# The last norm's residual in four pieces during the slot loop, and ScalarE's first row copies among the last shared sums

**Trace summary.** One profiled execution on the slowest core, in us unless ns is written; L12 is line 12 of the kernel. 1 busy time (PEld: TensorE's weight loads), 2 busy tenths in 40 slices (PEclk: granted clock), 3 DMA queues, 4 the chain that ended last, 5 costly groups with the idle time before them and its releaser, 6 DMA issues. The chain is left out here.

```text
span 1493.1 us, 28615 instructions
## 1 busy us (share of the span) xinstructions
PE 1440.4 (96%) x10069; PEld 1268.5 (85%) x10069; DVE 1002.8 (67%) x2376; ACT 840.2 (56%) x1973; POOL 538.4 (36%) x559
## 2 busy tenths in 40 slices
PE   5999997999999999999999999999999998999997
PEld 4899997898999999999999999999988776777775
DVE  4577765787687687687777777777776794332226
ACT  5778875665466466566566556566555412454335
POOL 2122311332233233233233233233233505777763
PEclk8999999999999999999999999999999999999999
DMA  3000000000000000000000000000000753333336
GB/s 116 9 28 12 24 30 22 8 15 8 8 15 9 8 15 8 8 15 8 8 15 8 8 15 8 8 15 8 1 5 1 187 135 120 103 103 103 102 117 252
DMA packets 47818, 63.04 MB, mean 42 GB/s; under 512 B 13232, under 2 KB 34560, under 8 KB 47552
## 3 DMA queue, kind: packets, MB, share of 16 engines
q1 hardware_dynamic: 40096, 40.49, 8.8%
q0 software_dynamic: 7584, 20.72, 4.4%
HBM read 44.54 MB, written 16.65 MB: 41 GB/s over the span
## 5 line engine op out<-in xcount | busy, mean ns | idle before, releaser
L1176 POOL TENSOR_TENSOR a_prob<-a_prob,a_inv 128x256 f32<-128x256 f32 (+6 forms) x224 | 282.5, 1268 | 564.1 <-DVE a_inv L1150 563.7
L1068 ACT ACTIVATE a_pthi<-psum 128x512 fp32r<-128x512 f32 (+3 forms) x384 | 180.1, 491 | 204.2 <-PE psum L1032 204.0
L1114 DVE TENSOR_TENSOR a_ptlo<-psum,a_pthi 128x512 fp32r<-128x512 f32 (+3 forms) x384 | 204.2, 550 | 51.8 <-ACT a_pthi L1068 50.9
L1095 ACT ACTIVATE a_prob<-psum,a_nmx 128x256 f32<-128x256 f32 (+6 forms) x224 | 177.9, 795 | 54.4 <-DVE a_nmx L1145 32.7
L1145 DVE TENSOR_REDUCE a_nmx<-psum 128x1 f32<-128x1024 f32 (+7 forms) x256 | 191.2, 753 | 9.0 <-ACT a_prob L1095 0.5
L1032 PE MATMUL psum<-ident,a_prob 128*128 128x128 f32 x1120 | 153.8, 274 | 2.9 <-ACT a_prob L1095 2.4
L1032 PEld LDWEIGHTS psum<-ident,a_prob 128*128 128x128 f32 x1120 | 129.7, 141 | 11.1 <-ACT a_prob L1095 3.0
L43 PE MATMUL psum<-a_qkhi 128*128 128x512 f32 (+4 forms) x384 | 138.1, 360 | 0.0
L45 PE MATMUL psum<-a_pthi,a_vlo 128*128 128x512 f32 (+3 forms) x384 | 132.7, 345 | 0.0
L44 PE MATMUL psum<-a_ptlo,a_vhi 128*128 128x512 f32 (+3 forms) x384 | 132.4, 345 | 0.0
L43 PE MATMUL psum<-a_pthi,a_vhi 128*128 128x512 f32 (+3 forms) x384 | 132.3, 345 | 0.0
(11 more groups left out here) (333 smaller groups left out, 3977.4 us busy)
## 6 DMA issues: line engine op xcount, KB each, us to landing
e_wr<-picked_rows SPq DMA_DIRECT2D x16, 512.0 KB, 9.5
e_wr<-in_moe_w SPq DMA_DIRECT2D x8, 512.0 KB, 5.7
g_xf<-in_xT SPq DMA_DIRECT2D x8, 256.0 KB, 4.0
x<-g_x SPq DMA_DIRECT2D x8, 256.0 KB, 2.3
aw_in<-in_aw_v SPq DMA_DIRECT2D x8, 256.0 KB, 2.7
aw_in<-in_aw_q SPq DMA_DIRECT2D x8, 256.0 KB, 2.7
aw_in<-in_aw_k SPq DMA_DIRECT2D x8, 256.0 KB, 2.8
aw_in<-in_aw_o SPq DMA_DIRECT2D x8, 256.0 KB, 2.8
```

The source lines that it names most:

```text
L1068: return nc.scalar.activation(out, of, ACT.Copy, scale=scale)
L1095: return nc.scalar.activation(probs(s)[:, 0:(t + 1) * P], scores(u, t), ACT.Exp, bias=stat(nmx, u, t), accum_out=stat(tot, u, t))
L1114: return nc.vector.tensor_tensor(out, of, hi.bitcast(F32), ALU.subtract)
L1176: nc.gpsimd.tensor_tensor(x, x, stat(inv, u, t).broadcast_to([P, (t + 1) * P]), ALU.mult).then_inc(pool_s, 1)
```

**Starting point.**

| What | Value |
|---|---|
| Time of the kernel before, median of 3 | 1494.0 us |
| Profiled execution, its own time | 1494.83 us |
| Span of the profiled execution | 1493.1 us |
| TensorE matmul, busy | 1440.4 us (96%) |
| VectorE / ScalarE / GpSimd, busy | 67% / 56% / 36% |
| Load of `x1` in one piece, line 1324 | issued at 1244.8 us, landed 9.6 us later |
| First gather issued (line 1386) | 1239.66 us |

**Task.**

```python
    gu = jnp.einsum('th,eih->tei', x2, w1)
    g, u = (gu[..., :I], gu[..., I:])
    act = jax.nn.silu(g) * u
    down = jnp.einsum('tei,ehi->teh', act, w2)
    routed = jnp.einsum('te,teh->th', wfull, down)
    ...
    shared = jax.nn.silu(sg) * su @ sh_down_w.T
    return hid + (routed + shared).reshape(b, s, h)
    ...
    x = x + _layernorm(_L0_ffn_ref(_layernorm(x, axis=-1), ...), axis=-1)
```

**Change tried.** The 2 MB load of `x1`, issued when the shared expert's last sums were done, becomes four loads of four token tiles each, which wait until 16, 32, 48 and 64 slots have been copied out of PSUM (`og`). GpSimd waits for all four. ScalarE, which copied the last block's two halves of shared sums and then the rows of slots 0 and 1, now takes rows 0, first half, rows 1, second half. TensorE's `ta` of slots 0 and 1 waits for the staged sums by itself, since the order on ScalarE no longer ensures it.

```diff
-            sp.wait_ge(S["s_down"], HC)
-            sp.dma_start(x1[:].rearrange("p t n -> p (t n)"), dram["x1"].rearrange("p c n -> p (c n)")).then_inc(s_x1, 16)
+            x1_dram = dram["x1"].rearrange("p c n -> p (c n)")
+            for k in range(4):
+                sp.wait_ge(S["og"], 16 * (k + 1))
+                sp.dma_start(x1[:, 4 * k:4 * k + 4, :].rearrange("p t n -> p (t n)"), x1_dram[:, 4 * k * D:4 * k * D + 4 * D])\
+                    .then_inc(s_x1, 16)
...
-            pool.wait_ge(s_x1, 16)
+            pool.wait_ge(s_x1, 64)
...
             def ta(j):
                 pe.wait_ge(S["act"], j + 1)
-                if j >= 2:
+                if j < 2:
+                    pe.wait_ge(S["s_staged"], 2 * NB)
+                else:
                     pe.wait_ge(S["aT"], j - 1)
...
-            def stage(t):
+            def stage(t, halves=(0, 1)):
                 act.wait_ge(S["s_down"], 3 * t + 3)
-                for i in range(2):
+                for i in halves:
...
-            stage(NB - 1)
...
             act.wait_ge(S["s_down"], HC)
             copy_xT(0)
+            stage(NB - 1, (0,))
             copy_xT(1)
+            stage(NB - 1, (1,))
             silu(0)
```

**Predicted.** TensorE was taken to set the pace, one slot every 2.49 us, except at the start, where it waited for slot 4's gather. Some 2.8 us, with smaller gains, summed to 3.3: 1494.0 - 3.3 = 1490.7 us, range 1487.5 to 1494.5.

**Outcome.** About level: a run takes 0.27% less time than it did.

The changed kernel took 1492.37 us (median of 20 runs, 1490.85 to 1494.87). The kernel before, run beside it, took 1495.95 us (20 runs, 1492.54 to 1499.93). The ratio is 0.9973, 95% interval 0.9967 to 0.998: about 4.0 us faster (0.0027 x 1495.95). The profiled executions differ by 3.5 us (spans 1493.1 and 1489.6 us).

What follows compares the result with a forecast made beforehand.

Steps and rivals of the forecast that it cites:

- TensorE's idle time before slot 4's turn: Start of the slot loop: TensorE's 1.18 us wait for slot 4's gather would go once the load moves away.
- Perhaps 1 us more: Start of the slot loop: the sequencer, having waited less, reads the next experts' numbers earlier; perhaps 1 us gained.
- The sum of 3.3 us: Whole change: the total gain forecast, taking 1494.0 us to 1490.7 us.
- its 2.8: Start of the slot loop: idle 1.18 us plus 1.63 us of slow products given back, some 2.8 us.
- the second part: ScalarE's new copy order: slot 0's rows copied about half a us earlier, worth 0 to 0.3 us.
- The slow products behind it: Products after slot 4's turn: next group began 4.12 us later instead of 2.49; 1.63 us would be given back.
- The later quarters: Later in the slot loop: four load pieces meet gathers nine slots ahead and scatters with four buffers; no stall expected.
- The 9.6 us feared for four stalls: Slower case: each quarter holds up a needed scatter and TensorE, four times 2.4 us, giving 1500.3 us; slower by over 0.5%: 0.03.

**Why the prediction was right.**

The main cause: the 2 MB load of the residual, issued as the slot loop began, held the gather of slot 4 for 8.6 us where TensorE could do without it for 7.3; with the four later loads it lands after 2.9 us, and TensorE no longer waits for it. With these loads alone, ScalarE's order left as it was, the kernel took 1491.89 us against 1496.69 (ratio 0.9968, 0.9956 to 0.998), as much as with the whole change (0.9973, 0.9967 to 0.998). 1490.7 us had been forecast, 3.3 us less than before; 1492.37 us was measured, 3.6 us less by the medians and 4.0 by the ratio. The kernel before ran at 1495.95 us beside it, not at the 1494.0 of its first three runs, which is why the gain is closer than the time.

- *TensorE's idle time before slot 4's turn, 1.18 us, would go.* Right: the turn came 6.74 us after the first product (1253.59 - 1246.85) and now comes after 5.40 (1252.60 - 1247.20): 1.34 us.
- *Perhaps 1 us more, where the sequencer reads the experts' numbers earlier.* Right, and put too low in the sum: from slot 4's turn to the product behind it 1.75 us before, 0.71 after, 1.04 us less. The sum of 3.3 us leaves 0.5 us beyond its 2.8 for this and for the second part together. That the reading fills this time is taken from the order of the instructions and from the idle time being put down to issue; no run took the reading away.
- *The slow products behind it, 1.63 us.* Somewhat too large: 1.37 us. The next group of products begins 2.75 us later now (1256.06 - 1253.31 on the chain of waits), where 2.49 had been put in, the pace of the loop further on (4.12 - 2.75 = 1.37). The 1.19 us that the prediction set beside 2.71 is the part of the four products that lies on the chain; the whole four take 1.45 us here in the kernel after. These four products ran at a granted clock of 0.50 in the profile of before. They need not: with the load back at its old place and only ScalarE's new order, TensorE stood idle 1.04 and 1.34 us around that turn and the four took 1.45 us at a clock of 1.00. So this term is not in every execution. It is probably in most: the mean granted clock was 0.988 or less in 14 of 24 executions of the kernel before (1497.3 us on average against 1495.3 for the other ten), and in none of ten once matmuls filled TensorE's wait; but the mean does not say where the clock fell.
- *The later quarters stall nobody.* Right for TensorE: one scatter took 5.0 us and ScalarE waited 0.9 us once. The 9.6 us feared for four stalls did not come.
- *The second part is worth 0 to 0.3 us, as the first product waits for the sequencer's reading.* Right in the amount. Slot 0's rows are copied 0.51 us after their turn began (1245.84 - 1245.33), 0.82 before: 0.3 us earlier, where half a us had been put. But the first product follows the turn by 1.87 us after and 1.88 before. Alone this part gave a ratio of 0.9989 (0.9979 to 0.9998), and on top of the later loads nothing (0.9973 against 0.9968 without it).

The three terms at the loop's start came to 3.75 us (1.34 + 1.04 + 1.37) in the profiles, where the sum had 3.3. The first two were put too low and the third too high; that these errors partly cancelled is luck.

What the prediction did not see: it spoke as if the load had to move. With the four loads left at the old place the gather landed after 6.0 us, in time, and the kernel took 1491.97 us against 1496.69 (0.9967). With one load behind slot 16 it took 1492.75 against 1496.8 (0.9977). Moving the load without cutting it, or cutting it along the free axis without moving it, is enough. Four loads at the old place cut by partitions, 32 with 16 KB each, gave nothing (1.0006), and the gather took 9.7 us. In both kernels with four loads at the old place, the gather was issued 0.14 us behind the first load and ahead of the other three, so the order of issue alone does not let it through.

The Trainium skill, page DMA: Bandwidth & Descriptors, section Queues, rings and completion order, says that a DMA engine takes turns between the queues it has work for, a whole packet from each. The gather's 8.6 us beside 16 KB packets and 6.0 beside 4 KB ones agree; the run cut by partitions does not tell whether that is all.

**What to carry to other kernels.**

A transfer that nobody needs soon can still sit on the critical path, through the gathers that it shares the DMA engines with. Compare the time from a gather's issue to its use with its landing time. Below that slack, 7.3 us here, delay cost nothing: landings of 2.9 and 6.0 us gave the same time. Past it TensorE waits: with landings of 8.6 and 9.7 us it stood idle 1.18 and 2.31 us, and a lower clock may come on top. Where a load cannot move, cutting it along the free axis, all partitions in each piece, may be enough, as it was here.

**What was not expected of the hardware.**

- The same 2 MB held a gather of 128 rows of 1 KB for 8.4 to 8.9 us as one load of 16 KB per partition, 6.0 us as four of 4 KB per partition, and 9.7 us as four of 32 partitions; alone such a gather lands in 2.8 us. The Trainium skill, page DMA: Bandwidth & Descriptors, section Rules for kernel authors, says of two transfers to disjoint halves of the partitions that they serialize, and advises one transfer over 128 partitions. The four quarters of the run landed one after the other too, 4.9, 7.2, 9.9 and 12.4 us after their issues, and as a whole they were slower than the one load, which took 9.6 us.
- TensorE's granted clock fell to 0.50, the level of 1.2 GHz, after idle stretches of 1.18 and 1.31 us with one turn between, and stayed at 1.00 after 1.04 and 1.34 us with the load at its old place and ScalarE's new order, and after 2.31 and 1.35 us with the load cut by partitions (there the profile is of the fastest of ten executions). The length of the idle time alone does not settle it.
- The row of the wait before the first product names ScalarE's copy (1.24 or 1.25 us) in the profiles. Starting that copy 0.3 us earlier against the turn changed nothing; the weight loads' row beside it says issue (1.48 us).
